# A message-passing layer on one core: 352 rows and 160 columns instead of 384 and 128, and loops of two bodies a round

## The chip, the cores and the metric

The kernel runs on one core of one Trainium2 chip. The metric is the device time of one execution in microseconds (us). A core has five engines that run at the same time: PE (TensorE, matrix products), DVE (VectorE), ACT (ScalarE), POOL (GpSimd) and SP (SyncE, which here only issues DMAs). A name with a q behind it (SPq, ACTq) is the engine's sequencer, which issues DMAs and handles registers and branches.

## What is computed

The input is 12,500 nodes of 64 numbers and 212,500 edges, sorted by destination, with 64 numbers each:

```python
h = jnp.maximum(_layernorm(x, axis=-1), 0.0)
msg = jax.nn.relu(jnp.concatenate([h[src], edge_attr_64], axis=1) @ W_pre + b_pre)
z_sum = segment_sum(msg, dst)            # per node; deg counts its edges
z = z_sum / jnp.maximum(deg, 1.0)[:, None]
h2 = jax.nn.relu(z @ W_up + b_up) + h
out = x + jnp.where(deg[:, None] > 0, h2, h)
```

## The kernel before

The edges are cut into 415 **chunks** of 512 and a short tail. A chunk is four **tiles** of 128 edges, and its 512 x 128 input block stands in one of ten ring buffers (`comb`, `RING = 10`): columns 64 to 127 of a tile are the edges' own numbers (one DMA of 128 KB for each chunk, issued by SP in `load_next_edges`, line 325), columns 0 to 63 are the rows `h[src]`, which have to be fetched by index from `h_table` in HBM. For each chunk PE transposes the four tiles (`turn`, line 655), DVE copies the result to `comb_t` (`evacuate`, line 1010), PE multiplies with `W_pre` (`multiply`, line 661), DVE takes the maximum with the bias (`message`, line 1016), and PE sums the messages by destination with a one-hot matrix (`sum_window`, line 685; the counts in `count_window`, line 696), which DVE adds to `acc` (`add_window`, line 1031). PE's order for chunk n is: turn n, count n, sum n-1, multiply n.

The chunks 0 to 14 are written out. The 400 others are 20 **bodies** of 20 chunks; u is the place of a chunk in its body (0 to 19), i the body (0 to 19). PE, DVE, ACT, SP and POOL have a loop of their own over the bodies, one body in a round. PE and DVE stop between body 9 and body 10 for the tail and some checks (`MIDDLE`). At u = 6 and 16 PE projects 300 finished nodes (`project`, lines 703 and 704), and at u = 8 and 18 DVE finishes 300 (`finish`, line 1056), for which SP loads and stores three more DMAs.

From body 1 on the rows `h[src]` come in three ways:

- **gathers**: POOL issues an indirect DMA for a tile (`gather`, line 495). A body has 80 tiles, and POOL gathers 76 of them;
- **rows**: the last tile (`ROW_J`) of the chunks at u = 3, 10 and 17 (`ROW_U`) is fetched row by row. The offsets of up to 28 rows come into registers with one TENSOR_LOAD (`load_offsets`, line 302), and each row is a DMA of 256 bytes (`fetch_rows`, line 310). Of the 128 rows of a tile SP issues 56 (`ROW_SP`), in small portions between its other DMAs: `SP_PARTS` gives each of the 20 chunks 8 rows, or 12, with eight TENSOR_LOADs in a body. The portions for a tile go out behind the edges of its own chunk and of the five or six chunks after it. ACT issues the other 72 (`fetch_tile`), with three TENSOR_LOADs, once PE has turned the chunk that was in the buffer;
- **columns**: for the last tile at u = 18 (`COL_U`) DVE copies 128 single columns of the transposed table of all nodes in SBUF (`copy_columns`, line 987; eight in each chunk from u = 2 to 17, with a TENSOR_LOAD for each eight in `load_places`, line 978). The table holds two nodes in a column, so `choose_half` (line 995) blanks the half of the other node, and `multiply_cols` multiplies the result `col_h` with `w_twice` (line 673).

What keeps the order around these: SP loads the edges of chunk n, and POOL gathers it, once PE has turned chunk n-10 (`wait_ge(turned, n - 9)`). PE waits in `turn` for the edges, the gathers and, at `ROW_U`, for all rows:

```python
if u in ROW_U:
    r = ROW_U.index(u)
    pe.wait_ge(rows_by_sp[r], ROW_BY_SP * i)
    pe.wait_ge(rows_by_act[r], ROW_BY_ACT * i)
turn(n, k % RING, uses, tiles)
```

Of the kernel before, what the change touches and what calls it, by code (L numbers as in the profile page):

```python
# [5 lines left out]
def gnn_kernel(nc, x, src, dst, edge, W_pre, b_pre, W_up, b_up, out):  # L6
# [5 lines left out]
    F = D + DE  # L12
# [25 lines left out]
    MIDDLE = BODIES // 2  # L38
    AT_MIDDLE = FIRST + SC * MIDDLE
    PAIRS = RAW // 2  # L40

# [6 lines left out]
    ROW_SP = 56  # L48
    ROW_LOAD = 28
    ROW_BY_SP, ROW_BY_ACT = 16 * ROW_SP, 16 * (P - ROW_SP)  # L50
# [26 lines left out]
    assert all(len(at) * COL_PART == P and at[-1] < u for at, u in zip(COL_AT, COL_U))  # L77
    assert len({(U + u) % RING for u in ROW_U + COL_U} | {U - 1, RING - 1}) == ROW_TILES + COL_TILES + 2

# [48 lines left out]
    half_table = nc.dram_tensor("half_table", [BODIES, COL_TILES * P], f32)  # L128
# [3 lines left out]
    with ExitStack() as ctx:  # L132
# [3 lines left out]
        def sem(name):  # L136
# [51 lines left out]
        row_src = acc[0:BODIES, 1, ZERO_PAST:ZERO_PAST + (ROW_TILES + COL_TILES) * CHUNK].bitcast(i32).rearrange(  # L188
            "i (r e) -> i r e", r=ROW_TILES + COL_TILES)
# [3 lines left out]
        col, col_h, col_half = ([sb(f"{name}{c}", [P, P]) for c in range(COL_TILES)] for name in ("col", "col_h", "col_half"))  # L193
        w_twice = sb("w_twice", [P, F])

        col_off, own_half = sb("col_off", [BODIES, COL_TILES * P], i32), sb("own_half", [P, 1])
# [25 lines left out]
        src_f, src_p, src_k, src_h = (t[0:BODIES, 0:COL_TILES * P] for t in (  # L222
            more_res[0][:, :, :].rearrange("p s f -> p (s f)"), xh, upd, more_xh[0][:, :, :].rearrange("p s f -> p (s f)")))
# [42 lines left out]
        col_half_in, cols_copied, col_h_made = ([sem(f"{name}{c}") for c in range(COL_TILES)]  # L266
                                                for name in ("col_half_in", "cols_copied", "col_h_made"))
# [48 lines left out]
        def _(sp):  # L316
# [35 lines left out]
            for c, u in enumerate(COL_U):  # L352
                sp.dma_start(row_src[:, ROW_TILES + c, :], body_chunks[:, u, :]).then_inc(row_src_in, 16)
# [863 lines left out]
```

## Time and profile before

| | |
|---|---|
| time, median of 3 runs | 2022.42 us (2018.38 to 2027.19) |
| the profiled execution | 2019.84 us, of which the span from first to last instruction is 2018.0 us |
| busy share of the span | PE 78%, POOL 75%, PE weight load 68%, DVE 57%, ACT 3% |
| granted TensorE clock, mean | 0.782 of full speed |
| chain that ended last | SPq 62%, issue 18%, PE 11%, DVE 4% |

A busy share counts an engine's work and not what its sequencer does: SP, which issues 3,192 rows, is never busy in this sense, nor is ACT while it issues its 4,104. The gap of POOL before each gather is sequencer time too ("issue"). The chain is followed back from the last instruction to what released each step.

### The profile page before, as it was taken

Reading aid. Unit: us, or ns where it says so; the run is one execution under the profiler, and the core shown is the slowest. Engines: PE = TensorE matmul, PEld = TensorE weight load, DVE = VectorE, ACT = ScalarE, POOL = GpSimd, SP = SyncE. Lnnn points to the kernel's source line nnn. Section 1 sums busy time; section 2 is a strip of 40 time slices with the busy share of each in tenths; the row PEclk is TensorE's granted clock in tenths of the full one; section 3 lists DMA queues with packets and bytes.
Section 4 is the critical chain, followed back from the end, with each engine's and each line's share of the span. In section 5 each row is a group of like instructions: output and inputs, shape, how many; then the busy total and the mean of one; then the engine's idle time right before and its main releaser. Section 6 shows DMA issues by size and latency. Waiting matters only on the chain.

```text
span 2018.0 us, 53064 instructions
## 1 busy us (share of the span) xinstructions
PE 1573.1 (78%) x10747; PEld 1373.3 (68%) x10747; DVE 1159.7 (57%) x4635; ACT 65.3 (3%) x120; POOL 1503.8 (75%) x1593
## 2 busy tenths in 40 slices
PE   1789888888787888878878886868787877768678
PEld 0678777777676777767667675757676766667567
DVE  7456646565555556555557464646474655555556
ACT  6320000000000000000000000000000000000000
POOL 7777777777777777777777777777777777777773
PEclk9799767777777868687778687867786877787788
DMA  6333333323332323332333333232323332323231
GB/s 184 73 65 67 65 61 60 64 60 63 60 63 60 68 58 65 60 64 57 63 60 64 62 63 61 59 64 60 61 62 63 60 64 57 64 60 65 58 68 35
DMA packets 383115, 130.73 MB, mean 65 GB/s; under 512 B 353509, under 2 KB 356227, under 8 KB 382675
## 3 DMA queue, kind: packets, MB, share of 16 engines
q1 hardware_dynamic: 323830, 74.59, 17.5%
q0 software_dynamic: 50720, 52.01, 13.4%
q14 instruction: 340, 2.79, 0.5%
q10 hardware_dynamic: 8208, 1.07, 0.3%
q8 instruction: 17, 0.28, 0.1%
HBM read 121.08 MB, written 6.41 MB: 63 GB/s over the span
## 4 chain that ended last, share of the span: by engine, by line
SPq 62%; issue 18%; PE 11%; DVE 4%; POOL 1%; DMA 1%; ACTq 1%; ACT 1%; DVEq 0%; POOLq 0%
SPq L310 37%; SPq L302 11%; SPq L325 10%; PE bank L685 4%; PE bank L661 4%; POOL comb L495 1%; PE bank L655 1%; ACTq L310 1%; ACT nodes L560 1%; SPq L321 1%; SPq L396 1%; SPq L386 1%; PE bank L696 1%; SPq L387 1%; DMA h_part<-h_table 1%
## 5 line engine op out<-in xcount | busy, mean ns | idle before, releaser
L495 POOL DMA_INDIRECT comb<-h_table,src_idx x1524 | 1443.3, 947 | 466.3 <-issue 453.8
L685 PE MATMUL bank<-onehot,msg 128*128 128x64 f32 x3320 | 568.1, 326 | 23.9 <-DVE msg L1016 6.4
L661 PE MATMUL bank<-w_pre,comb_t 128*128 128x128 f32 x3168 | 561.4, 333 | 4.3 <-ACT comb_t L583 4.3
L685 PEld LDWEIGHTS bank<-onehot,msg 128*128 128x128 f32 x3320 | 504.4, 232 | 68.5 <-DVE msg L1016 42.2
L661 PEld LDWEIGHTS bank<-w_pre,comb_t 128*128 128x128 f32 x3168 | 498.9, 239 | 4.4 <-issue 4.4
L655 PE MATMUL bank<-ident,comb 128*128 128x128 f32 x1660 | 328.1, 333 | 201.8 <-DMA comb<-h_table,src_idx 97.9
L1010 DVE COPY comb_t<-bank 128x512 f32<-128x512 f32 x400 | 274.7, 687 | 298.4 <-PE bank L655 291.2
L1016 DVE TENSOR_TENSOR msg<-bank,b_neg 128x512 f32<-128x512 f32 x415 | 286.3, 690 | 225.0 <-PE bank L661 204.8
L655 PEld LDWEIGHTS bank<-ident,comb 128*128 128x128 f32 x1660 | 247.2, 174 | 225.4 <-issue 193.7
L696 PE MATMUL bank<-onehot,ones_half 128*1 128x64 bf16 x1660 | 129.1, 205 | 147.5 <-DVE onehot L1003 93.4
L696 PEld LDWEIGHTS bank<-onehot,ones_half 128*1 128x1 bf16 x1660 | 67.6, 86 | 245.5 <-issue 221.4
L1003 DVE TENSOR_TENSOR onehot<-bank,rel_cols 128x256 f32<-128x256 f32 x415 | 175.2, 422 | 101.9 <-issue 84.4
L987 DVE COPY col<-nodes 128x1 f32 x2432 | 221.2, 147 | 5.7 <-issue 4.7
L1031 DVE TENSOR_TENSOR acc<-acc,bank 128x128 f32 x415 | 119.5, 288 | 133.6 <-PE bank L685 122.5
L704 PE MATMUL bank<-b_last,sums 1*75 1x65 f32 x320 | 61.6, 277 | 0.0
L703 PE MATMUL bank<-w_up,sums 128*75 128x65 f32 x320 | 60.4, 276 | 0.1
L1056 DVE TENSOR_TENSOR xh<-x_part,h_part 75x256 f32<-75x256 f32 x40 | 16.8, 419 | 68.4 <-DMA h_part<-h_table 68.4
L495 POOL DMA_INDIRECT comb<-in_x_dram,first_idx x40 | 39.6, 990 | 13.8 <-issue 11.9
L703 PEld LDWEIGHTS bank<-w_up,sums 128*75 128x75 f32 x320 | 40.1, 166 | 11.2 <-DVE sums L1052 1.2
L704 PEld LDWEIGHTS bank<-b_last,sums 1*75 1x75 f32 x320 | 37.5, 159 | 12.9
L673 PE MATMUL bank<-w_twice,col_h 128*128 128x128 f32 x38 | 12.8, 433 | 42.7 <-DVE col_h L995 42.7
L673 PEld LDWEIGHTS bank<-w_twice,col_h 128*128 128x128 f32 x38 | 8.0, 261 | 46.7 <-DVE col_h L995 46.5
(134 smaller groups left out, 313.3 us busy)
## 6 DMA issues: line engine op xcount, KB each, us to landing
comb<-h_table ACTq DMA_DIRECT2D x4104, 0.2 KB
comb<-in_edge_attr_dram SPq DMA_DIRECT2D x415, 128.0 KB
comb<-h_table SPq DMA_DIRECT2D x3192, 0.2 KB
comb<-h_table,src_idx POOLq DMA_INDIRECT x1524
x_part<-in_x_dram SPq DMA_DIRECT2D x40, 75.0 KB
h_part<-h_table SPq DMA_DIRECT2D x40, 75.0 KB
out_dram<-res SPq DMA_DIRECT2D x40, 75.0 KB
nodes<-in_x_dram SPq DMA_DIRECT2D x3, 768.0 KB, 10.1
```

Source lines behind the costliest of these rows:

```text
L302: offsets = nc.values_load_multi_w_load_instructions(bass.at_runtime_partition(row_off[0:1, r, first:past], i), engines=[kind], min_val=0, ...
L310: eng.dma_start(comb[slot][p:p + 1, ROW_J, 0:D].bitcast(mybir.dt.uint8), h_bytes[bass.ds(offsets[p], D * 4)].rearrange("(a b) -> a b", a=1 ...
L325: sp.dma_start(comb[k][:, :, D:F], edge_chunks[bass.ds(n, 1), :, :, :].rearrange("c p j f -> (c p) j f")).then_inc(edge_in[k], 16)
L495: pool.indirect_dma_start(out=comb[k][:, j, 0:D], out_offset=None, in_=table[:, :], in_offset=bass.IndirectOffsetOnAxis(ap=index[:, j:j + ...
L655: last = pe.transpose(ps_t[k % 2][:, j * P:(j + 1) * P], comb[k][:, j, :], ident[:, :])
L661: last = pe.matmul(ps_m[k % 2][:, j * F:(j + 1) * F], comb_t[k % 2][:, j, :], w_pre[:, :], start=True, stop=True)
L685: last = pe.matmul(ps_w[k % 2][:, 0:WIN], msg[k % 2][:, j, :], onehot[k % U][:, j, :], start=(j == 0), stop=(j == J - 1))
L696: pe.matmul(ps_w[k % 2][0:1, WIN:2 * WIN], ones_half[:, :], upper[:, j, 1::2], start=(j == 0), stop=(j == J - 1))
L987: copied = dve.tensor_copy(col[c][:, e:e + 1], node_cols[:, bass.ds(place, 1)])
L1003: dve.tensor_tensor(onehot[k % U][:, :, :], ps_iota.unsqueeze(1).broadcast_to([P, J, WIN]), rel.unsqueeze(2).broadcast_to([P, J, WIN]), AL ...
L1010: dve.tensor_copy(comb_t[k % 2][:, :, :], ps_t[k % 2][:, :].rearrange("p (j e) -> p j e", j=J)).then_inc(evacuated, 1)
L1016: dve.tensor_tensor(msg[k % 2][:, :, :], ps_m[k % 2][:, :].rearrange("p (j f) -> p j f", j=J), b_neg[:, :].unsqueeze(1).broadcast_to([P, J ...
```

## The change

Three things are changed together.

1. **Rows and columns.** The last tile at u = 17 becomes one of both kinds (`MIXED = 96`): its first 96 edges stay rows, the last 32 become columns. A body then has 128 + 128 + 96 = 352 rows and 32 + 128 = 160 columns. SP issues 48 rows of each tile, ACT 80, 80 and 48. POOL's 76 gathers stay. DVE's columns are spread anew: eight in each chunk from u = 0 to 14 and at 17 for the tile at u = 18, sixteen at u = 15 and 16 for the mixed one.
2. **The mixed tile's product.** `multiply_cols` makes the partitions 0 to 95 of the fourth tile with a product of their own, and the partitions 96 to 127 from edges and columns. The halves of both tiles come with one DMA (`HALF_AHEAD`), and the scratch tiles in which the columns' places are worked out are others.
3. **Loops.** The loops of SP, ACT, PE and DVE take two bodies in a round, one behind the other. The loop of POOL stays as it is. `MIDDLE` becomes 11, and body 11 of PE and DVE stands between two loops; ACT's body 1 stands ahead of its loop.

```diff
-    MIDDLE = BODIES // 2
+
+    MIDDLE = BODIES // 2 + 1
+    assert (MIDDLE - 1) % 2 == 0 and (BODIES - MIDDLE - 1) % 2 == 0
...
-    ROW_SP = 56
+    ROW_SP = 48
+    MIXED = 96
+    ROW_PAST = (P, P, MIXED)
     ROW_LOAD = 28
-    ROW_BY_SP, ROW_BY_ACT = 16 * ROW_SP, 16 * (P - ROW_SP)
+    ROW_BY_SP, ROW_BY_ACT = 16 * ROW_SP, [16 * (past - ROW_SP) for past in ROW_PAST]
...
-    COL_U = (18,)
-    COL_AT = (range(2, 18),)
-    COL_AHEAD = (7,)
-    COL_TILES, COL_LOAD = len(COL_U), 8
-    COL_PART = P // len(COL_AT[0])
...
+    COL_U = (ROW_U[-1], 18)
+    COL_LOAD = 8
+    COL_FIRST = (MIXED, 0)
+    COL_SIZE = [P - first for first in COL_FIRST]
+    COL_TILES, COL_ALL = len(COL_U), sum(COL_SIZE)
+    COL_PARTS = {u: [] for u in range(SC)}
+    for c, (chunks, loads) in enumerate((((15, 16), 2), ((*range(0, 15), 17), 1))):
+        for q in range(COL_SIZE[c] // COL_LOAD):
+            COL_PARTS[chunks[q // loads]].append((c, COL_FIRST[c] + COL_LOAD * q))
+        assert chunks[-1] < COL_U[c] and len(chunks) * loads * COL_LOAD == COL_SIZE[c]
...
+    HALF_AHEAD = 12
...
-    half_table = nc.dram_tensor("half_table", [BODIES, COL_TILES * P], f32)
+    half_table = nc.dram_tensor("half_table", [BODIES, COL_ALL], f32)
...
-        src_f, src_p, src_k, src_h = (t[0:BODIES, 0:COL_TILES * P] for t in (
-            more_res[0][:, :, :].rearrange("p s f -> p (s f)"), xh, upd, more_xh[0][:, :, :].rearrange("p s f -> p (s f)")))
+        src_h = sb("src_h", [BODIES, COL_ALL])
+        src_f = sums[0:BODIES, :, :].rearrange("i c n -> i (c n)")[:, 0:COL_ALL]
+        src_p = stats[0:BODIES, :, :].rearrange("i k s -> i (k s)")[:, 0:COL_ALL]
+        src_k = col_off[:, :].bitcast(f32)
...
-            def load_halves(i, c):
+            def load_halves(i):
 
                 if not isinstance(i, int) or i > 1:
-                    sp.wait_ge(col_h_made[c], i - 1)
+                    sp.wait_ge(col_h_made[COL_TILES - 1], i - 1)
                     sp.sem_inc(col_loads_begun, 1)
-                sp.dma_start(col_half[c][:, :], half_table[bass.ds(i, 1), c * P:(c + 1) * P].broadcast_to([P, P])
-                             ).then_inc(col_half_in[c], 16)
+                sp.dma_start(col_half[:, :], half_table[bass.ds(i, 1), :].broadcast_to([P, COL_ALL])).then_inc(col_half_in, 16)
...
-                        if u in COL_AHEAD and not first:
-                            load_halves(i, COL_AHEAD.index(u))
+                        if u == HALF_AHEAD and not first:
+                            load_halves(i)
...
             load_body(1)
-            with sp.Fori(2, BODIES) as i:
-                load_body(i)
+            with sp.Fori(1, BODIES // 2) as i:
+                load_body(2 * i)
+                load_body(2 * i + 1)
...
-                for first in range(ROW_SP, P, ROW_LOAD):
-                    past = min(first + ROW_LOAD, P)
+                for first in range(ROW_SP, ROW_PAST[r], ROW_LOAD):
+                    past = min(first + ROW_LOAD, ROW_PAST[r])
...
-            with act.Fori(1, BODIES) as i:
+            for r in range(ROW_TILES):
+                fetch_tile(1, r)
+            with act.Fori(1, BODIES // 2) as i:
                 for r in range(ROW_TILES):
-                    fetch_tile(i, r)
+                    fetch_tile(2 * i, r)
+                for r in range(ROW_TILES):
+                    fetch_tile(2 * i + 1, r)
...
-                o = ps_m[k % 2][:, ROW_J * F:J * F]
-                pe.matmul(o, comb_t[k % 2][D:F, ROW_J, :], w_pre[D:F, :], start=True, stop=False)
+
+                first = COL_FIRST[c]
+                if first:
+                    pe.matmul(ps_m[k % 2][0:first, ROW_J * F:J * F], comb_t[k % 2][:, ROW_J, 0:first], w_pre[:, :],
+                              start=True, stop=True)
+                o = ps_m[k % 2][first:P, ROW_J * F:J * F]
+                pe.matmul(o, comb_t[k % 2][D:F, ROW_J, first:P], w_pre[D:F, :], start=True, stop=False)
...
-            with pe.Fori(1, MIDDLE) as i:
-                body(i)
+            with pe.Fori(0, (MIDDLE - 1) // 2) as i:
+                body(2 * i + 1)
+                body(2 * i + 2)
...
-            with pe.Fori(MIDDLE, BODIES) as i:
-                body(i)
+            body(MIDDLE)
+            with pe.Fori((MIDDLE + 1) // 2, BODIES // 2) as i:
+                body(2 * i)
+                body(2 * i + 1)
...
-                for c, at in enumerate(COL_AT):
-                    if u in at:
-                        first = COL_PART * (u - at[0]) + COL_LOAD * part
-                        places = nc.values_load_multi_w_load_instructions(
-                            bass.at_runtime_partition(col_off[0:1, c * P + first:c * P + first + COL_LOAD], i),
-                            engines=[mybir.EngineType.DVE], min_val=0, max_val=PAIRS_OF_ROWS * P - 1,
-                            skip_runtime_bounds_check_because="the sources are nodes")[1]
-                        return [(c, e, place) for e, place in zip(range(first, first + COL_LOAD), places)]
-                return []
+                if part >= len(COL_PARTS[u]):
+                    return []
+                c, first = COL_PARTS[u][part]
+                at = sum(COL_SIZE[:c]) + first - COL_FIRST[c]
+                places = nc.values_load_multi_w_load_instructions(
+                    bass.at_runtime_partition(col_off[0:1, at:at + COL_LOAD], i),
+                    engines=[mybir.EngineType.DVE], min_val=0, max_val=PAIRS_OF_ROWS * P - 1,
+                    skip_runtime_bounds_check_because="the sources are nodes")[1]
+                return [(c, e, place) for e, place in zip(range(first, first + COL_LOAD), places)]
...
             def choose_half(i, c):
-                dve.wait_ge(col_half_in[c], 16 * i)
+                dve.wait_ge(col_half_in, 16 * i)
                 dve.sem_inc(halves_begun, 1)
                 dve.wait_ge(cols_copied[c], i)
-                dve.scalar_tensor_tensor(out=col_h[c][:, :], in0=col_half[c][:, :], scalar=own_half[:, 0:1], in1=col[c][:, :],
-                                         op0=ALU.is_equal, op1=ALU.mult).then_inc(col_h_made[c], 1)
+                at = sum(COL_SIZE[:c])
+                dve.scalar_tensor_tensor(out=col_h[c][:, :], in0=col_half[:, at:at + COL_SIZE[c]], scalar=own_half[:, 0:1],
+                                         in1=col[c][:, :], op0=ALU.is_equal, op1=ALU.mult).then_inc(col_h_made[c], 1)
...
-                with_cols = not isinstance(i, int)
+                with_cols = not (isinstance(i, int) and i == 0)
...
-                    for part in range(1, COL_PART // COL_LOAD if with_cols else 0):
+                    for part in range(1, len(COL_PARTS[u]) if with_cols else 0):
...
-            with dve.Fori(1, MIDDLE) as i:
-                body(i)
+            with dve.Fori(0, (MIDDLE - 1) // 2) as i:
+                body(2 * i + 1)
+                body(2 * i + 2)
```

## Rows read from the trace of the kernel before

**Rows 1.** The page: busy engines, and two parts of the chain that ended last

```profile
PE 1573.1 (78%) x10747; PEld 1373.3 (68%) x10747; DVE 1159.7 (57%) x4635; ACT 65.3 (3%) x120; POOL 1503.8 (75%) x1593
...
SPq 62%; issue 18%; PE 11%; DVE 4%; POOL 1%; DMA 1%; ACTq 1%; ACT 1%; DVEq 0%; POOLq 0%
```

**Rows 2.** Line 495, POOL's gathers: ns min/median/max, first and last start

```profile
L495 POOL DMA_INDIRECT comb<-h_table,src_idx x1524: 940/944/1242, 84.6 to 1991.6; - x191
...
  issue: 471.1, 1540
  PE bank L655: 11.3, 37
```

**Rows 3.** What PE waited for from 190 to 1000 us (us, times, longest)

```profile
PE bank L655 <- DMA comb<-h_table,src_idx: 89.0, 60, 3.6
PE bank L696 <- DVE onehot L1003: 26.4, 9, 3.6
PE bank L655 <- DMA comb<-h_table: 6.8, 4, 2.5
```

**Rows 4.** What PE waited for from 1100 to 1980 us

```profile
PE bank L655 <- DMA comb<-h_table: 79.8, 21, 9.0
```

**Rows 5.** SP's loop, line 449, over the whole execution

```profile
L449 SPq FUSED_REGOPS  x18: 64/67/73, 243.5 to 1892.0; - x18
```

**Rows 6.** The same line from 1000 to 1025 us: a branch, the next round

```profile
L449 SPq COMPARE_BRANCH  x1: 54/54/54, 1016.6 to 1016.6; - x1
L449 SPq FUSED_REGOPS  x1: 69/69/69, 1019.2 to 1019.2; - x1
```

**Rows 7.** Timeline of SP near the end: 28 rows (start us, us)

```profile
1988.61 8.97 SPq L310 DMA_DIRECT2D comb<-h_table  x28
```

**Rows 8.** Line 302 from 1136 to 1231 us, one body's loads of offsets

```profile
L302 ACTq TENSOR_LOAD <-row_off x9: 1240/1916/2117, 1142.2 to 1221.4; - x9
...
L302 SPq TENSOR_LOAD <-row_off x8: 917/1844/2088, 1147.9 to 1230.4; - x8
```

**Rows 9.** Timeline of ACT: 45 rows, one load among them

```profile
1702.93 17.09 ACTq L310 DMA_DIRECT2D comb<-h_table  x45
```

**Rows 10.** Timeline of POOL: a body's last gather, bodies 1, 4, 19

```profile
278.35 0.94 POOL L495 DMA_INDIRECT comb<-h_table,src_idx  x1 [0.30 <-issue]
...
563.98 0.94 POOL L495 DMA_INDIRECT comb<-h_table,src_idx  x1 [0.31 <-issue]
...
1991.63 0.94 POOL L495 DMA_INDIRECT comb<-h_table,src_idx  x1 [0.30 <-issue]
```

**Rows 11.** Timeline of DVE: evacuation of that chunk, the same bodies

```profile
286.66 0.68 DVE L1010 COPY comb_t<-bank 128x512 f32<-128x512 f32 x1
...
575.75 0.69 DVE L1010 COPY comb_t<-bank 128x512 f32<-128x512 f32 x1
...
2007.50 0.68 DVE L1010 COPY comb_t<-bank 128x512 f32<-128x512 f32 x1
```

**Rows 12.** Timeline of PE at the lower clock, 563 to 575 us

```profile
565.26 1.97 PE L685 MATMUL bank<-onehot,msg 128*128 128x64 f32 x8
567.02 2.02 PE L661 MATMUL bank<-w_pre,comb_t 128*128 128x128 f32 x8
...
571.88 1.59 PE L669 MATMUL bank<-w_pre,comb_t 128*128 128x128 f32 x6
573.41 0.79 PE L671 MATMUL bank<-w_pre,comb_t 64*128 64x128 f32 x2
```

**Rows 13.** Timeline of PE at full clock, 2003 to 2008 us

```profile
2007.64 1.10 PE L685 MATMUL bank<-onehot,msg 128*128 128x64 f32 x8
```

**Rows 14.** Three stretches, gathers alone: length, POOL busy (count), clock

```profile
86.00:184.00 98.00, 74.23 (x79) 0.94 0.34 68
190.00:1000.00 810.00, 612.64 (x648) 0.76 0.31 62
```

**Rows 15.** Line 987 from 190 to 1000 us: the column copies

```profile
L987 DVE COPY col<-nodes x1080: 134/145/156, 205.6 to 998.8; 128x1 f32 x180
```

**Rows 16.** Line 978 in the same stretch: loads of the columns' places

```profile
L978 DVEq TENSOR_LOAD <-col_off x136: 592/599/784, 204.5 to 999.3; - x136
```

More of the change, by code:

```diff
@@ L67, in gnn_kernel @@
     assert len(SP_PARTS) == SC and all((U + u) % RING not in (U - 1, RING - 1) for u in ROW_U)
-    COL_U = (18,)
-    COL_AT = (range(2, 18),)
-    COL_AHEAD = (7,)
-    COL_TILES, COL_LOAD = len(COL_U), 8
-    COL_PART = P // len(COL_AT[0])
-    assert all(len(at) * COL_PART == P and at[-1] < u for at, u in zip(COL_AT, COL_U))
-    assert len({(U + u) % RING for u in ROW_U + COL_U} | {U - 1, RING - 1}) == ROW_TILES + COL_TILES + 2
+    COL_U = (ROW_U[-1], 18)
[9 more added lines that the diff above has]
+    HALF_AHEAD = 12
+    assert len({(U + u) % RING for u in ROW_U + COL_U} | {U - 1, RING - 1}) == ROW_TILES + COL_TILES - 1 + 2
     NK = N // P
@@ L186, in gnn_kernel @@
         src_idx = [sb(f"src_idx{k}", [P, 2 * U, J], i32) for k in range(2)]
[L188 to L189 removed]
+        row_src = acc[0:BODIES, 1, ZERO_PAST:ZERO_PAST + (ROW_TILES + COL_TILES - 1) * CHUNK].bitcast(i32).rearrange(
+            "i (r e) -> i r e", r=ROW_TILES + COL_TILES - 1)
         row_off = sb("row_off", [BODIES, ROW_TILES, P], i32)
[L193 removed]
+        col, col_h = ([sb(f"{name}{c}", [P, size]) for c, size in enumerate(COL_SIZE)] for name in ("col", "col_h"))
+        col_half = sb("col_half", [P, COL_ALL])
         w_twice = sb("w_twice", [P, F])
[L196 removed]
+        col_off, own_half = sb("col_off", [BODIES, COL_ALL], i32), sb("own_half", [P, 1])
         onehot = [sb(f"onehot{k}", [P, J, WIN]) for k in range(U)]
@@ L265, in gnn_kernel @@
         col_off_made, half_table_stored = sem("col_off_made"), sem("half_table_stored")
-        col_half_in, cols_copied, col_h_made = ([sem(f"{name}{c}") for c in range(COL_TILES)]
-                                                for name in ("col_half_in", "cols_copied", "col_h_made"))
+        col_half_in = sem("col_half_in")
+        cols_copied, col_h_made = ([sem(f"{name}{c}") for c in range(COL_TILES)] for name in ("cols_copied", "col_h_made"))
         nodes_turned, nodes_swapped, w_twice_made = sem("nodes_turned"), sem("nodes_swapped"), sem("w_twice_made")
@@ L351, in _ @@
             sp.dma_start(row_src[:, 0:ROW_TILES, :], row_chunks).then_inc(row_src_in, 16)
-            for c, u in enumerate(COL_U):
+            for c, u in enumerate(COL_U[1:]):
                 sp.dma_start(row_src[:, ROW_TILES + c, :], body_chunks[:, u, :]).then_inc(row_src_in, 16)
@@ L1149, in _ @@
             dve.wait_ge(tail_added, 2)
-            with dve.Fori(MIDDLE, BODIES) as i:
-                body(i)
+            body(MIDDLE)
+            with dve.Fori((MIDDLE + 1) // 2, BODIES // 2) as i:
+                body(2 * i)
+                body(2 * i + 1)
             add_window(CHUNKS - 1, CHUNKS - 1, *load_bases(CHUNKS - 1, 1))
```

14 lines of the change are left out of this document (8 added, 6 removed).

## The prediction, made before the changed kernel was run

> **What bounds the kernel now.** I read the page's busy line and chain first [rows 1]. They disagree: PE is busiest, POOL next, and yet 62% of the chain is SPq. So I went to the engine that never waits. POOL's 1,524 gathers of the bodies run from 84.6 to 1991.6 us, which is 1907.0 / 1523 = 1.252 us each: 0.944 us of work and 0.30 us of issue before each. Of its idle time 471.1 us are issue and 11.3 us a wait for PE, in 37 pieces of at most 0.3 us [rows 2]. POOL is thus without a pause from the first body to the last, 76 x 1.252 = 95.2 us a body, and only fewer gathers could end it sooner. It ends at 1991.63 + 0.94 = 1992.57 [rows 10]; the span ends at 2018.0. What can be won lies in the 25.4 us behind that.
>
> The second view is PE's waits in two halves. Up to 1000 us PE waits 89.0 us for gathers and 6.8 for rows [rows 3]; from 1100 us on, it waits 79.8 us for rows [rows 4] and hardly for gathers. Something took the lead from POOL on the way. It is SP: its rounds begin from 243.5 to 1892.0 us, 17 periods of 97.0 us [rows 5], 1.8 us more than POOL's 95.2. SP's edges run far ahead at first, so this is hidden until the head start is used up; then its rows come late, and PE falls back by nearly 2 us in each body. In the bodies 11 to 19 the view of SP's waits lists none: it issues without a pause.
>
> The third view measures PE's **lag**: from the end of a body's last gather to DVE's evacuation of that chunk. Body 1: 286.66 - 279.29 = 7.4 us; body 4: 575.75 - 564.92 = 10.8; body 19: 2007.50 - 1992.57 = 14.9 [rows 10, 11]. Body 1 is the smallest and body 4 the largest of the bodies 1 to 8, and the mean of the eight is 8.7. (In between it is larger still: with no more edges behind them, the very last rows come sooner, and PE catches up a little.) From the last evacuation to the end are 2018.0 - 2007.5 = 10.5 us.
>
> **The change, part by part.**
>
> *POOL.* 76 gathers a body and its loop stay. Cost 0, and gain 0: it ends at 1992.6 again.
>
> *SP's rows.* 24 fewer a body. 28 rows take 8.97 us [rows 7], (8.97 - 0.23) / 27 = 0.32 us each, so 24 x 0.32 = 7.7 us. The portions need six loads of 24 offsets in place of eight of 8 to 28; at the median of 1.84 us [rows 8] two fewer are up to 3.7 us, and by registers (168 to 144) about 2; I take 2.6. A branch to the next round costs 1019.2 - 1016.6 = 2.6 us [rows 6], and every second one goes: 1.3 us a body. SP falls from 97.0 to 97.0 - 7.7 - 2.6 - 1.3 = 85.4 us, 9.8 below POOL's period. It keeps its head start, and the late rows of [rows 4] vanish. The one DMA for both halves in place of one for one costs nothing.
>
> *ACT's rows.* 45 rows with a load of some 1.95 us among them take 17.09 us [rows 9], so (17.09 - 1.95) / 44 = 0.34 us a row. A tile of 80 rows takes 27.5 us and three loads of at most 1.95 [rows 8], 33 us; it may start seven chunks after the one before, 7 x 95.2 / 20 = 33.3 us. That is tight and just holds; the tile of 48 takes 16.5 + 3.5 = 20 us. In all 86 us a body and half a branch, under 95.2. Its rows end 33 us after a buffer came free, and PE wants it ten chunks (48 us) after, so 15 us of cover are left.
>
> *DVE's columns.* 32 more a body, four groups of eight. A copy takes 0.145 us [rows 15] and a load of eight places 0.60 [rows 16]: at most 8 x 0.145 + 0.60 = 1.8 us a group, 7 us a body. DVE is busy 57% of the span [rows 1] and waits for PE otherwise, so I cost this at nothing; if that cover were gone, it would be 7 x 19 = 133 us. The two groups behind the messages of u = 15 and 16 can each hold up an evacuation by up to 1.8 us less PE's sum beside them, about 1; at u = 16 PE has the projection to do, and at u = 15 it waits for a gather.
>
> *The mixed tile.* PE does six products in place of four. At the lower clock (1.2 GHz) a pair of instructions takes about 0.5 us (1.53 us for three, from 571.88 to 573.41) [rows 12], so 1.0 us; at 2.4 GHz half of that. The wait for DVE's half of the columns is short, as `finish` doesn't fall on u = 17. I take 1.0 us, once a body, and as u = 17 is near the end of the last body, it counts once on the path; bounds 0 (hidden in waiting for the last gathers) and 2.
>
> *Loops.* PE waits 26.4 us in 9 pieces, 2.9 us each, for DVE's first one-hot of a round [rows 3]: DVE's branch. Every second goes, 27 us in all. But the lag they leave is used up within five or six chunks, since PE needs less than a chunk of POOL for one of its own; in the last body none of it is left. On the path: 0. Its bounds: 0 and 3 us.
>
> **The sum.** Without SP's lateness the last body looks like the bodies 1 to 8: PE in step with POOL, with a lag of 8.7 us at the last chunk. Why not less: waiting lowers the granted clock, from 2.4 to 1.2 GHz. A chunk's sum then takes 1.97 us instead of 1.10 [rows 12, 13], and the projection at u = 16 and the two short chunks of three gathers (u = 17, 18) leave PE behind in every one of these bodies. So 1992.6 + 8.7 (lag) + 1.0 (mixed tile) + 10.5 (rest) = 2012.8 us of span, 5.2 less than 2018.0. With the 1.84 us around the span it is 2014.6 against the profiled 2019.84, and with the factor 2022.42 / 2019.84 to the median of the runs, **2017 us**.
>
> **One rule that speaks against this change.** In the stretch from 86 to 184 us no column is copied and 79 gathers are busy for 74.23 us, 0.940 each; from 190 to 1000 us there are 1,080 copies, the first at 205.6, and 648 gathers of 612.64 us, 0.945 each [rows 14, 15]. So 1.67 copies cost a gather at most 5.8 ns, 3.5 ns a copy, and 608 more copies cost at most 2.1 us; I take 0 and keep 2.1 for the range. The Trainium skill (SBUF — State Buffer, "SBUF: two separate sides") says that a VectorE copy of fp32 from SBUF to SBUF locks GpSimd out of the shared port, so that it can't write the descriptors of its DMAs. By that rule each added copy would hold POOL up for its whole length. The trace does not agree for copies of a single element; the sum by the rule is the third rival below.
>
> **The rivals.**
>
> *SP's lateness was all there is (faster).* PE waits for a gather in 60 places [rows 3], and is then right behind it; for turning the chunk behind its landing I take 3 us as an estimate (0 is the bound). If the last body ended so, with the mixed tile hidden, the span would be 1992.6 + 3 + 10.5 = 2006.1 us, 2010.5 in the median, 0.6% less. For it: there is no branch ahead of body 19 any more. Against it: none of the eight bodies in step was below 7.4 at its last chunk. Chance 0.16.
>
> *Another queue takes SP's place (no gain).* ACT's tiles of 80 rows have 33.3 us and need 33. If rows cost ACT 0.40 us instead of 0.34, a tile takes 38 us, and yet a body (208 rows) only 83 + 14 = 97, 2 us over POOL's period. That gives back the old lag late in the kernel: 2020 to 2026. In ACT's favour: the 15 us of cover, and that its rate of today was measured beside SP's rows, which become fewer. Chance 0.12.
>
> *POOL is held up by the columns (slower).* 608 copies of 0.145 us [rows 15], and POOL gathers in 75% of the time [rows 1]: 608 x 0.145 x 0.75 = 66 us, so 2083. It makes the kernel slower by over 0.5% from (10 + 5) us / 608 = 25 ns for each copy on, seven times what the trace allows. The mechanism is the Trainium skill's rule above; its place would be the gap or the length of the gathers. Chance 0.03.
>
> *The change doesn't reach the end.* That DVE or PE with longer rounds come to a period over 95.2 us, with added work at u = 15 to 18 and the lower clock: 1 us (PE) and 2 us (DVE) a body against 89.0 us of waiting in nine bodies [rows 3], 10 a body. It would be 2020 to 2030. Chance 0.05.
>
> **How the numbers follow.** The forecast has 0.64, with its own range 2012 to 2022: the lag in step from 7.4 to 10.8, the bounds of the mixed tile, 2 us for gathers, and the spread of the runs, which were 2018.4 to 2027.2 with one kernel. 0.5% (10 us) is about what a measurement of this kernel can tell from no change, and 5 us are half of that. Faster by over 0.5% (below 2012.3) takes the first rival and a little of the forecast: 0.20. Slower (over 2032.5) takes the third and a little of the fourth: 0.05. The rest, 0.75, is the same. The range for 8 in 10 reaches to 2007 for the first rival and to 2025 for the second.
>
> **What the profile after would show.** The gathers last 0.944 us with 0.30 before each, and the last begins near 1991.6: if it begins later by 10 us or more, a column costs POOL something. PE's waits after 1100 us are for gathers, as in [rows 3], and rows cost it below 10 us in all; if they stay at 50 or more, ask whether SP's period fell (to near 95.2, with waits for PE in it) or ACT is late. DVE's wait for `h_part` before line 1056, which grew as SP fell back, shrinks. The lag at the last chunk is 8 to 11 us. PE waits for the one-hot in 9 or 10 places, not 19. What would make me wrong: a POOL whose pace hangs on the rows' DMAs, which no stretch with rows and without columns shows.

## The result, and the profile of the changed kernel

The changed kernel takes 2013.01 us (median of 18 runs, 2006.46 to 2018.76) against 2022.26 for the kernel before (18 runs, 2017.14 to 2027.19): a ratio of 0.9961 with a 95% interval of 0.995 to 0.9971, 9 us less. That is inside the 0.5% that the prediction counts as the same, 4 us under the forecast of 2017 and inside its range. The 18 runs are not spread evenly: ten lie from 2006.5 to 2013.3, eight from 2017.4 to 2018.8, and none between. The profiled execution took 2010.95 us (span 2008.8) against 2019.84 (span 2018.0).

The page of the changed kernel, for [rows 1]: busy engines, and two parts of the chain that ended last.

```profile
PE 1661.0 (83%) x10823; PEld 1427.3 (71%) x10823; DVE 1224.7 (61%) x5263; ACT 65.3 (3%) x120; POOL 1502.1 (75%) x1593
...
POOL 55%; issue 20%; PE 15%; DVE 4%; DMA 3%; ACT 1%; POOLq 1%; DVEq 1%; SPq 0%
```

SPq has gone from 62% of the chain to 0. The chain now runs through POOL, the engine that hardly paused before either. Its gathers (min/median/max ns, first and last start), for [rows 2]:

```profile
L509 POOL DMA_INDIRECT comb<-h_table,src_idx x1524: 940/944/1234, 85.3 to 1991.1; - x191
...
  issue: 470.5, 1542
  PE bank L673: 12.2, 40
```

POOL begins its last gather 0.5 us sooner than before; it neither gained nor lost. What PE waited for from 190 to 1000 us, for [rows 3]:

```profile
PE bank L673 <- DMA comb<-h_table,src_idx: 83.8, 59, 2.9
PE bank L719 <- DVE onehot L1032: 9.1, 7, 2.3
...
PE bank L673 <- DMA comb<-h_table: 5.3, 1, 5.3
```

and from 1100 to 1980 us, for [rows 4]:

```profile
PE bank L673 <- DMA comb<-h_table,src_idx: 88.8, 60, 3.4
PE bank L719 <- DVE onehot L1032: 8.3, 8, 2.0
```

The two halves now look alike. The 79.8 us of waiting for rows are gone, and 88.8 us of waiting for gathers stand in their place: PE is in step with POOL to the end. DVE's wait for `h_part`, 68.4 us in all before, is gone from its list as well. The next two views are SP's rounds, two bodies each, for [rows 5] (FUSED_REGOPS is the first instruction of a round), and what SP waited for from 1100 to 1980 us:

```profile
L462 SPq FUSED_REGOPS  x9: 73/74/83, 243.0 to 1767.0; - x9
```

```profile
SPq L339 <- PE bank L673: 97.0, 48, 11.7
```

(1767.0 - 243.0) / 16 = 95.25 us a body, POOL's own period, and of it 97.0 / 880 x 95.25 = 10.5 us are now waiting for PE. SP's own work is thus 84.8 us a body; the forecast was 85.4.

The end of the kernel, for [rows 10, 11]: POOL's last gather, and DVE's evacuation of that chunk.

```profile
1991.08 0.94 POOL L509 DMA_INDIRECT comb<-h_table,src_idx  x1 [0.30 <-issue]
```

```profile
1994.59 0.68 DVE L1039 COPY comb_t<-bank 128x512 f32<-128x512 f32 x1
```

The lag of body 19 is 1994.59 - 1992.02 = 2.6 us, where 9.7 were forecast (8.7 and the mixed tile's 1.0). From there to the end are 2008.8 - 1994.59 = 14.2 us, where 10.5 were forecast. PE's clock in the last stretches (length, PE busy and instructions, granted clock, DMA share, GB/s), and three rows of its timeline: a sum, the last wait ahead of the last chunk, and a multiplication:

```profile
1981.00:1987.00 6.00, 5.89 (x51) 1.00 0.17 31
1987.00:1992.00 5.00, 5.00 (x42) 1.00 0.15 27
1992.00:1997.00 5.00, 3.91 (x26) 0.83 0.11 22
1997.00:2003.00 6.00, 6.00 (x26) 0.50 0.00 0
```

```profile
1986.71 1.10 PE L708 MATMUL bank<-onehot,msg 128*128 128x64 f32 x8
...
1993.45 0.49 PE L696 MATMUL bank<-w_twice,col_h 128*128 128x128 f32 x2 [0.95 <-DVE col_h L1024]
...
1996.03 2.02 PE L679 MATMUL bank<-w_pre,comb_t 128*128 128x128 f32 x8
```

PE ran the last projection and the two short chunks at 2.4 GHz (1.00) and waited 0.95 us for DVE's half of the columns. It turned the last chunk at 1993.78 without a wait for its gathers, and had 1.2 GHz (0.50) from 1997 us on. Against before: POOL -0.5, the lag 14.9 to 2.6 (-12.3), the rest 10.5 to 14.2 (+3.7): together 9.1 of the 9.2 us by which the span fell.

### The profile page after: what moved, and what is told of

Its sections match the earlier page's. It is cut to its first block, busy times and chain, and to the rows that moved or that the text cites. A ratio compares the mean times of both kernels' runs of the same rounds, so it can differ in the third digit from the quotient of the medians.

```text
span 2008.8 us, 53106 instructions
## 1 busy us (share of the span) xinstructions
PE 1661.0 (83%) x10823; PEld 1427.3 (71%) x10823; DVE 1224.7 (61%) x5263; ACT 65.3 (3%) x120; POOL 1502.1 (75%) x1593
## 4 chain that ended last, share of the span: by engine, by line
POOL 55%; issue 20%; PE 15%; DVE 4%; DMA 3%; ACT 1%; POOLq 1%; DVEq 1%; SPq 0%
POOL comb L509 55%; PE bank L708 5%; PE bank L679 4%; DMA comb<-h_table,src_idx 3%; PE bank L673 2%; PE bank L727 1%; PE bank L726 1%; ACT nodes L574 1%; PE bank L719 1%; DVE msg L1045 1%; DVE stats L862 1%; PE bank L687 1%; POOLq L535 0%; PE bank L696 0%; DVE onehot L1032 0%
## 5 line engine op out<-in xcount | busy, mean ns | idle before, releaser
L708 PE MATMUL bank<-onehot,msg 128*128 128x64 f32 x3320 | 583.3, 332 | 17.5 <-DVE msg L1045 8.5
L708 PEld LDWEIGHTS bank<-onehot,msg 128*128 128x128 f32 x3320 | 518.7, 238 | 59.5 <-DVE msg L1045 29.1
L679 PE MATMUL bank<-w_pre,comb_t 128*128 128x128 f32 x3016 | 542.8, 337 | 4.4 <-ACT comb_t L597 4.2
L673 PE MATMUL bank<-ident,comb 128*128 128x128 f32 x1660 | 337.4, 340 | 218.7 <-DMA comb<-h_table,src_idx 191.1
L679 PEld LDWEIGHTS bank<-w_pre,comb_t 128*128 128x128 f32 x3016 | 482.2, 243 | 4.7 <-issue 4.4
L1015 DVE COPY col<-nodes 128x1 f32 x3040 | 282.4, 148 | 13.4 <-issue 9.6
L727 PE MATMUL bank<-b_last,sums 1*75 1x65 f32 x320 | 67.7, 301 | 0.0
L726 PE MATMUL bank<-w_up,sums 128*75 128x65 f32 x320 | 66.4, 300 | 0.1
L726 PEld LDWEIGHTS bank<-w_up,sums 128*75 128x75 f32 x320 | 45.6, 186 | 12.6 <-DVE sums L1081 1.5
L687 PE MATMUL bank<-w_pre,comb_t 128*128 128x128 f32 x228 | 52.1, 390 | 0.0
L687 PEld LDWEIGHTS bank<-w_pre,comb_t 128*128 128x128 f32 x228 | 45.4, 289 | 0.0
L696 PE MATMUL bank<-w_twice,col_h 128*32 128x128 f32 (+1 forms) x76 | 24.0, 413 | 8.8 <-DVE col_h L1024 8.8
```

Of the source, the lines that this page charges most:

```text
L673: last = pe.transpose(ps_t[k % 2][:, j * P:(j + 1) * P], comb[k][:, j, :], ident[:, :])
L679: last = pe.matmul(ps_m[k % 2][:, j * F:(j + 1) * F], comb_t[k % 2][:, j, :], w_pre[:, :], start=True, stop=True)
L708: last = pe.matmul(ps_w[k % 2][:, 0:WIN], msg[k % 2][:, j, :], onehot[k % U][:, j, :], start=(j == 0), stop=(j == J - 1))
L726: pe.matmul(o, own[:, 0, q, :], w_up[:, :], start=True, stop=False)
L727: last = pe.matmul(o, own[0:rows, 1, q, :], b_last[0:rows, :], start=False, stop=True)
L1015: copied = dve.tensor_copy(col[c][:, at:at + 1], node_cols[:, bass.ds(place, 1)])
```

## The experiments

The theory after the result: POOL sets the pace at 95.2 us a body; SP no longer takes the lead from it; what is left at the end, lag and rest, hangs in good part on the clock that PE is granted there. The rivals: the loops and not the rows did it; the columns hold POOL; ACT is now nearly the bound.

**The rows and columns alone.** All four loops go back to one body a round, and the middle to body 10.

```diff
-            with sp.Fori(1, BODIES // 2) as i:
-                load_body(2 * i)
-                load_body(2 * i + 1)
+            with sp.Fori(2, BODIES) as i:
+                load_body(i)
...
```

> The changed kernel with its loops of one body a round, as before. Theory 1 (PE in step with POOL because SP is no longer late): SP's period is 97.0 less 7.7 and 2.6, so about 87 us, PE's waits after 1100 us are for gathers, and the time is that of the changed kernel within 0.2%, 2010 to 2016. Theory 2 (the longer rounds brought the gain, since PE loses about 3 us a round at the branch): the time is that of the kernel before, 2022, within 0.15%.

Measured: 2017.26 us (12 runs, 2011.59 to 2023.23), ratio 0.9984 (0.9968 to 1.0). PE's waits from 1100 to 1980 us:

```profile
PE bank L667 <- DMA comb<-h_table,src_idx: 98.1, 69, 3.2
PE bank L713 <- DVE onehot L1023: 27.0, 9, 3.3
```

Waits for rows are gone from the list as in the changed kernel, so SP is no longer late. Yet the median gained little: it lies above the 2010 to 2016 of theory 1, and nearer to what theory 2 expected. The kernel was run once more, with a profile of its own.

> The kernel with the rows and columns of the change and loops of one body, which gave a ratio of 0.9984 (0.9968 to 1.0) where the whole change gave 0.9961 (0.995 to 0.9971), though its trace showed the same lag of 2.7 us at the last chunk. If the two do the same thing, a second measurement comes out near 0.996 and the two intervals meet; if the shorter rounds cost it half of the gain, it comes out at 0.998 again.

Measured: 2019.38 us (12 runs, 2013.46 to 2022.18), ratio 0.9988 (0.9975 to 1.0), so it is 0.998 again and not 0.996. The two profiles of this one kernel have spans of 2009.8 and 2017.1 us. DVE's last evacuation and PE's last two stretches, first profile:

```profile
1995.43 0.68 DVE L1030 COPY comb_t<-bank 128x512 f32<-128x512 f32 x1
```

```profile
1985.00:1995.00 10.00, 9.02 (x72) 1.00 0.14 29
1995.00:2008.00 13.00, 10.46 (x51) 0.55 0.05 10
```

and second profile:

```profile
2002.05 0.69 DVE L1030 COPY comb_t<-bank 128x512 f32<-128x512 f32 x1 [0.16 <-PE bank L667]
```

```profile
1985.00:1995.00 10.00, 10.00 (x47) 0.50 0.11 20
1995.00:2008.00 13.00, 13.00 (x60) 0.50 0.03 6
```

POOL's last gather ended at 1992.75 in the first and 1990.84 in the second, so the lag is 2.7 us in the one and 11.2 in the other, and the rest 14.4 and 15.1. The rest of what PE does there is the same, and its granted clock is not: 1.00 in the one and 0.50 in the other. One kernel thus has a last body with the short lag of the first rival in one execution, and with a lag of the forecast's kind in another. The two endings are 9.2 us apart (17.1 and 26.3), the two groups of run times above some 7 us from middle to middle. Whether each group is one ending isn't shown, as only profiled executions show theirs.

This also bears on why the median gained little. The kernel before, with its late rows, needed 14.9 + 10.5 = 25.4 us behind its last gather, with PE at full clock in nearly all of it; the second profile, without late rows, needs 11.2 + 15.1 = 26.3. With PE at 1.2 GHz at the end, being in step with POOL won nothing.

**The loops alone.** The kernel before, with two bodies a round on the four engines; 384 rows and 128 columns stay.

```diff
-            with sp.Fori(2, BODIES) as i:
-                load_body(i)
+            with sp.Fori(1, BODIES // 2) as i:
+                load_body(2 * i)
+                load_body(2 * i + 1)
...
```

> The kernel before with loops of two bodies a round and body 11 between them, rows and columns as before (384 and 128). Theory 1: SP's period falls only by half a branch, 97.0 less 1.3 is 95.7 us against POOL's 95.2. It then loses 0.5 us a body in place of 1.8, about 10 us in all, and its head start of 35 us in the first bodies lasts to the end: rows stay in time, and this alone gives 2008 to 2016. Theory 2 gives about the same, so what tells is PE's wait for rows after 1100 us: below 15 us by theory 1, and as before (79.8 us) with a gain all the same by theory 2. If SP does not speed up at all, the time stays at 2022 and both parts of the change are needed for nothing here.

Measured: 2013.6 us (8 runs, 2009.55 to 2016.58), ratio 0.9959 (0.9943 to 0.9975). SP's rounds, and PE's waits from 1100 to 1980 us:

```profile
L449 SPq FUSED_REGOPS  x9: 68/74/83, 242.8 to 1778.7; - x9
```

```profile
PE bank L660 <- DMA comb<-h_table,src_idx: 84.5, 47, 3.5
PE bank L678 <- DVE col_h L1003: 22.4, 8, 6.8
PE bank L660 <- DMA comb<-h_table: 19.2, 9, 3.1
```

SP now takes (1778.7 - 242.8) / 16 = 96.0 us a body, only 1.0 less than before, and that is enough to cut PE's waits for rows from 79.8 to 19.2 us. The whole gain in time is there with the loops alone. The excess of SP over POOL fell from 1.8 to 0.8 us a body, 34 to 15 us over 19 bodies. In the kernel before, the lag grows without a break only from body 9 on (8.1 at body 7, 9.7 at 8, 11.8 at 9, 27.4 at 18), so the head start covered some 8 x 1.8 = 14 us, as an estimate, and not the 35 us that the expectation names. That is nearly all of the 15 us that are left. The 10.3 us a body of rows and loads that the forecast set against SP bought nothing more in time.

The profiled execution reached its 2008.6 us of span in another way than the changed kernel: POOL's last gather ended at 1995.40, 2.8 us later than before, DVE's last evacuation began at 1998.50 (a lag of 3.1 us), and from there to the end were 10.1 us, with PE at full clock but for its last instructions. Why POOL was later isn't known.

**48 rows on SP, 80 on ACT, in the kernel before.**

```diff
-    ROW_SP = 56
+    ROW_SP = 48
```

> The kernel before with one number changed: SP issues 48 rows of each tile and ACT 80, no columns added. SP is relieved exactly as in the change. If SP alone was the late queue, the gain of the change shows (2010 to 2016). My sum says that ACT becomes the bound instead: three tiles of 80 rows at 0.34 us and 5.7 us of loads are 33 us each, and with a branch 102 us a body against POOL's 95.2, so POOL is held up once ACT is late: 2090 to 2125, over 3% slower, with POOL waiting for PE and PE for rows.

Measured: 2114.05 us (4 runs), ratio 1.0454 (1.0431 to 1.0476), as expected. ACT's loop:

```profile
L619 ACTq FUSED_REGOPS  x19: 50/50/56, 174.3 to 1991.5; - x19
```

(1991.5 - 174.3) / 18 = 100.96 us a body: with three tiles of 80 rows (240) ACT takes the lead from POOL by 5.7 us in each body. Moving rows from SP to ACT alone is no way out. The mixed tile has to take ACT's share down to 208.

**40 rows on SP, 88 on ACT, in the changed kernel.**

```diff
-    ROW_SP = 48
+    ROW_SP = 40
```

> The changed kernel with 40 rows of each row tile on SP and 88, 88 and 56 on ACT in place of 48 and 80, 80, 48. By my rates ACT needs 0.34 us a row and 1.95 us a load: 36 + 36 + 23 + 1.3 = 96 us a body, 0.8 us over POOL's period, against a cover of 15 us: it is late only at the very end, or not at all, and the time stays within 0.3% of the changed kernel, 2008 to 2020. If rows cost ACT more than that (0.40 us), 107 us a body come out, POOL is held up, and the time is 2100 or more, as with 80 rows in all three tiles (2114).

Measured: 2049.54 us (4 runs), ratio 1.0135 (1.0107 to 1.0163). The expectation was wrong. ACT's loop:

```profile
L635 ACTq FUSED_REGOPS  x9: 59/59/59, 268.6 to 1821.9; - x9
```

(1821.9 - 268.6) / 16 = 97.1 us a body, 1.9 over POOL. I had overlooked that 88 rows need a fourth load of offsets: 190 loads in 19 bodies where the changed kernel has 152, so 10 a body for 8, with a median of 1.95 us. 232 x 0.34 + 10 x 1.95 = 98.4 us is an upper bound, as the fourth load of a tile fetches only four offsets and is among the shortest (0.52 us). POOL's last gather began at 1993.0, hardly later; it was PE that fell behind, to a lag of 40 us at the last chunk. In the changed kernel, ACT still pauses. Its timeline in one body shows the last rows ahead of the pause and the first behind it:

```profile
1427.91 1.96 ACTq L324 DMA_DIRECT2D comb<-h_table  x6
...
1441.63 2.57 ACTq L324 DMA_DIRECT2D comb<-h_table  x8
```

1441.63 - 1429.87 = 11.8 us, of which a load takes some 1.9, where 95.2 - 86 = 9 us were forecast to be free. At the same place one body later the gap is only 1530.85 - 1525.98 = 4.9 us, the load included. So the rival "another queue takes SP's place" didn't come about, but ACT had some 10 us to spare at this place in one body and 3 in the next.

**Each column copied twice.** A second copy of each column into a tile that nothing reads.

```diff
+                    dve.tensor_copy(twice[c][:, at:at + 1], node_cols[:, bass.ds(place, 1)])
```

> The changed kernel, with each of the 160 column copies of a body made twice (the first into a scratch tile): 3,040 copies of one column more, and no other engine gets more work. By my price (at most 3.5 ns of POOL for each copy) POOL's gathers last 0.945 to 0.955 us and POOL ends at most 11 us later than the 1992.0 of the changed kernel. If a copy locks GpSimd out for its length, 3,040 x 0.145 x 0.75 = 330 us: POOL ends near 2320. DVE gets 160 x 0.09 to 0.145 = 14 to 23 us more a body; it is busy 58 of 95 us, so it stays under POOL's period, though the lag of PE may grow by some us: 2010 to 2035 in all.

Measured: 2015.25 us (10 runs, 2007.93 to 2022.8), ratio 0.9967 (0.9951 to 0.9984). POOL's gathers:

```profile
L510 POOL DMA_INDIRECT comb<-h_table,src_idx x1524: 940/944/1232, 84.4 to 1990.8; - x191
```

3,040 more copies, five times what the change added, and POOL's last gather begins 0.3 us sooner than in the changed kernel. The rival in which columns hold POOL would have made it later by 3,040 x 0.148 x 0.75 = 337 us. The copies overlap one another, so a milder form of it goes by DVE's busy time, which rose by 1341.6 - 1224.7 = 116.9 us: 88 us. Neither shows. The Trainium skill (SBUF — State Buffer, "SBUF: two separate sides") speaks of an exclusive lock between VectorE and GpSimd; for copies of 128 x 1 beside gathers this trace shows none (0.944 us a gather with and without the added copies).

This execution has a third kind of ending. DVE's last evacuation, PE's wait for DVE's half of the columns, and PE's last but one stretch:

```profile
1995.33 0.68 DVE L1041 COPY comb_t<-bank 128x512 f32<-128x512 f32 x1
```

```profile
1994.19 0.49 PE L697 MATMUL bank<-w_twice,col_h 128*128 128x128 f32 x2 [1.30 <-DVE col_h L1026]
```

```profile
1990.00:2000.00 10.00, 8.56 (x68) 1.00 0.08 17
```

The lag is 1995.33 - 1991.72 = 3.6 us, and the rest 2005.8 - 1995.33 = 10.5 us: the ending of the first rival in both of its terms. PE waited longer here than in the changed kernel (1.30 us against 0.95) and kept 2.4 GHz all the same. A wait of this size thus doesn't decide which clock the last stretch gets; what does is open.

**One gather fewer.** POOL leaves out the fourth gather at u = 5, and PE doesn't wait for it; nothing takes its place.

```diff
-                               ROW_J if with_rows and u in ROW_U + COL_U else J)
+                               ROW_J if with_rows and u in ROW_U + COL_U + (5,) else J)
...
```

> The changed kernel without POOL's fourth gather at u = 5: of that tile the rows of h are left out (the block keeps what stood in the buffer), so the output is not the reference's. Nothing takes its place on another engine. If POOL alone sets the pace in the changed kernel and PE, DVE, SP and ACT have room, the time falls by 19 x 1.25 = 24 us, to 1989. If another chain is as long as POOL's period of 95.2 us (PE at its mixed clock, or ACT), it falls by less than 12 us, and PE's waits for gathers shrink to nothing while POOL waits for PE.

Measured: 1988.95 us (4 runs), ratio 0.9832 (0.981 to 0.9854), 24 us below the changed kernel, and 19 x 1.25 = 24. The last gather begins at 1968.9, 22.2 us sooner. This shows that POOL sets the time: nothing else stood in the way of some 24 us.

**PE kept busy.** Four more products of constants, into a bank that a later chunk overwrites, after each chunk of the bodies 1 to 19; and then only at u = 17 to 19 of the bodies 13, 15, 17 and 19.

```diff
+                    if not first:
+                        for j in range(4):
+                            pe.matmul(ps_t[k % 2][:, 0:P], ident[:, :], w_pre[:, :], start=True, stop=True)
```

> The changed kernel with four products more of constants on PE after each chunk of the bodies 1 to 19 (1,520 products; nobody reads them). They take 1.1 us a chunk at 2.4 GHz and 2.0 at 1.2. If PE's clock falls because PE waits, it now falls less often: granted clock over 0.85 in the mean, a sum of 1.10 us in most chunks and in the last stretch, where the changed kernel had 1.97. The end after the last evacuation then takes 10.5 us again in place of 14.2, and the time is 2008 to 2014. If the clock falls for another reason, PE has 20 x 2.0 = 40 us a body more to do on top of its 80 of 95: it becomes the bound, at 110 us a body and 2250 or more.

> The same products only after the chunks u = 17 to 19 of the bodies 13, 15, 17 and 19, the last ones of the program among them. If waiting lowers the clock, the last stretch runs at 2.4 GHz: 10.5 to 11.5 us from the last evacuation to the end in place of 14.2, but up to 3 us more of lag at the last chunk, as the products stand in its way: within 3 us of the changed kernel either way, 2009 to 2015. If the end takes 14 us again with the products there, the clock does not hang on PE's waiting.

Measured: 2013.76 us (7 runs), ratio 0.996 (0.9944 to 0.9976), and 2013.9 us (8 runs), ratio 0.9964 (0.9947 to 0.998). The mean granted clock rose from 0.765 to 0.921 in the first, so in the mean the clock follows how busy PE is kept. But the last evacuation was at 2004.66 and 2003.92, lags of 9.8 and 11.3 us, which fits that the added products stand in PE's own way just where it has short chunks to catch up in. The rest was 12.2 and 12.7 us with PE at full clock, above the 10.5 to 11.5 expected; four of the added products stand in it, 0.9 us. Clock bought with work is no gain here. It isn't bought for certain either: in the second kernel PE was busy without a pause from 1985 to 1995 us and had 0.50 all the while.

**Three tiles with columns.** A third tile at u = 12, 288 columns and 75 gathers a body; first with loads of eight places, two groups a chunk, then with loads of sixteen, one a chunk.

```diff
-    COL_U = (ROW_U[-1], 18)
-    COL_LOAD = 8
-    COL_FIRST = (MIXED, 0)
+    COL_U = (ROW_U[-1], 18, 12)
+    COL_LOAD = 16
+    COL_FIRST = (MIXED, 0, 0)
...
-    for c, (chunks, loads) in enumerate((((15, 16), 2), ((*range(0, 15), 17), 1))):
+    for c, (chunks, loads) in enumerate((((15, 16), 1), ((*range(8, 15), 17), 1), (range(0, 8), 1))):
...
```

> The changed kernel with a third tile of columns (at u = 12): POOL gathers 75 tiles a body in place of 76, DVE copies 288 columns in place of 160, in two groups of eight in each chunk from 0 to 17. If POOL alone sets the pace and DVE still has room: 19 gathers of 1.25 us fewer, 24 us less than the changed kernel, about 1989. If DVE's 16 more groups of 1.3 to 1.8 us a body (21 to 29 us on top of a DVE that is busy 58 of 95 us, and in the way of the evacuations) make the chain of PE and DVE longer than 94 us a body, POOL waits for PE and the time is 2020 to 2150.

> The kernel with three column tiles and 75 gathers a body again (288 columns), but with the places of sixteen columns loaded at once: one load and sixteen copies in each chunk from u = 0 to 17, all ahead of the window's addition, and no second load behind the message. With two groups a chunk the kernel took 2052.9, while twice the copies without more loads cost the changed kernel nothing measurable. If it was the second load and its place behind the message that made the chain of PE and DVE too long, this one keeps step with POOL and gains 19 x 1.25 = 24 us on the changed kernel: 1985 to 1996. If it was the number of columns, it stays over 2030.

Measured: 2052.9 us (6 runs, 2035.25 to 2076.06; the four shortest have a median of 2044.5), ratio 1.0155 (1.0111 to 1.0199); and 2005.26 us (6 runs, 2000.62 to 2012.76), ratio 0.9917 (0.9893 to 0.9941), the fastest kernel that computes everything. In the second, POOL's last gather begins at 1967.1, 24 us sooner. But the last evacuation is at 1994.89, a lag of 27 us. PE's waits from 1100 to 1980 us:

```profile
PE bank L719 <- DVE acc L1060: 92.0, 89, 3.4
PE bank L696 <- DVE col_h L1024: 19.6, 15, 1.8
```

No gather stands among its large waits any more; PE and DVE wait for each other, and that chain is now just slower than POOL's 75 x 1.25 = 93.9 us. The two kernels differ in the loads of places, two of eight or one of sixteen a chunk, and in where the second eight copies stand: behind the message in the first kernel, with the others ahead of the window's addition in the second. Together that made 48 us between the medians, or 39 by the four shortest runs. The loads by themselves, first kernel and second:

```profile
L1006 DVEq TENSOR_LOAD <-col_off x684: 592/605/844, 193.2 to 2010.1; - x171
```

```profile
L1006 DVEq TENSOR_LOAD <-col_off x342: 1094/1115/1342, 192.9 to 1983.6; - x171
```

Two loads of eight take 2 x 0.605 = 1.21 us, one of sixteen 1.115. The load alone saves 0.095 us a chunk, 342 x 0.095 = 32 us if all of it were on the path. How much the load did and how much the place of the copies wasn't taken apart.

**The columns behind the window.** The same kernel, with the load of places put ahead of the evacuation, and the copies behind the sum of the chunk before.

```diff
+                    columns = load_places(i, u, 0) if with_cols else []
                     evacuate(n, k)
...
-                    columns = load_places(i, u, 0) if with_cols else []
...
-                    copy_columns(columns)
                     add_window(n - 1, k - 1, bases[u])
+                    copy_columns(columns)
```

> The kernel with three column tiles, 75 gathers a body and one load of sixteen places a chunk (2005.3), with two lines of DVE moved: the places are loaded ahead of the evacuation, and the sixteen copies stand behind the window's addition, for which PE waited 85 to 89 us in each half of the trace. If that order is what keeps PE 27 us behind POOL at the end, the lag falls to about 10 us, PE waits for gathers again, and the time to 1986 to 1994. If the copies are in the way wherever they stand (now ahead of the message), it stays at 2000 to 2012.

Measured: 2070.26 us (6 runs, 2048.7 to 2076.31), ratio 1.021 (1.0168 to 1.0251), where 1986 to 1994 was expected, or 2000 to 2012 if the order doesn't matter. PE's waits from 1100 to 1980 us:

```profile
PE bank L708 <- DVE msg L1045: 82.4, 88, 2.1
PE bank L679 <- DVE comb_t L1039: 19.6, 70, 0.6
```

The wait for `acc` was gone, and one of about the same size for the message took its place: in both of the places tried, the next thing that PE needs comes behind the 16 copies. The waits don't account for the 65 us by which this kernel is slower than the one before it. Those show in PE's busy time, 1675.4 us against 1605.5, at a mean granted clock of 0.784 against 0.803 in the profiled executions. Why the new order costs that isn't shown.

## Why the prediction was right, and where it missed

- **POOL sets the pace, and isn't touched.** Right: the last gather began at 1991.1 as against 1991.6 before, and one gather fewer a body took 24 us.
- **SP took the lead, and falls out.** Right as to the wait: none for rows after 1100 us, SP's work 84.8 us a body against 85.4 forecast. That this alone brings the time didn't hold: the rows and columns alone do the same to SP and bring 0.1 to 0.2%.
- **ACT stays under POOL.** Right, with some 10 us to spare at one place in one body and 3 in the next, where 9 a body were forecast; eight more rows per tile with a fourth load undo it. (The sum for a tile, 27.5 + 3 x 1.95, is 33.4 us, not 33, and so no longer under the 33.3 us that it may take.)
- **The columns cost nothing.** Right, for POOL with five times as many, and for DVE with 32 more a body. With 16 a chunk DVE does hold PE up.
- **The loops: 0 on the path.** This step missed, as far as credit goes. The forecast put 10.3 of SP's 11.6 us on rows and loads and 1.3 on the branch. The loops alone give 0.9959, the rows and columns alone 0.9984 and 0.9988. SP only had to lose about 1 us a body. PE's waits for the one-hot were to be found in 9 or 10 places in place of 19; in the two stretches they went from 9 and 9 places to 7 and 8, but from 52.9 us to 17.4, more than the 27 us forecast. Why the rows and columns without the loops give less is open in part: their profiles show no wait for rows, 27.0 us of waits for the one-hot in place of 8.3, and two endings, of which the longer wins nothing on the kernel before. How much of the loops' gain is SP's branch and how much PE's and DVE's wasn't taken apart.
- **The mixed tile, 1.0 us.** About right at the lower clock: in the second profile of the rows and columns alone its two added pairs began 0.56 us apart. Whether it was hidden at 2.4 GHz isn't shown.
- **A lag of 8.7 at the last chunk.** Right for the bodies in step (the bodies 1 to 18 run from 3.8 to 11.7, mean 9.3, with the mixed tile in it, against 9.7), wrong for the profiled last body: 2.6. The argument "none of the eight bodies was below 7.4" was drawn from too few: the changed kernel has bodies of 3.8 and 4.9, and the rows and columns alone one of 2.9.
- **The rest, 10.5 us.** Mis-sized: 14.2, and 15.1 in the other ending. It was taken from an ending at 2.4 GHz [rows 13], and set behind a lag that the forecast itself explained by 1.2 GHz. The second profile of the rows and columns alone shows what such a lag goes with: 11.2 and then 15.1. In the changed kernel the clock fell only behind the short lag. With a lag of 3 and this rest the first rival would have had a span of 2009.8, and 2008.8 was measured; its own 2006.1 isn't out of reach either, as the loops alone (3.1 and 10.1) and the copies made twice (3.6 and 10.5, span 2005.8) show. The two misses, -7.1 and +3.7, partly cancel, and that is luck.

In sum, what the forecast said of POOL, SP and ACT held up to the last body. Of the end it had neither term right in the profiled execution, and the profiles of these kernels show at least three endings: short lag and full clock, short lag and low clock, long lag and low clock. The median, 2013.0, lies between the middles of the two groups of run times.

## What to carry to other kernels

Find the engine that never pauses, and measure the others by their lag behind it; only what is late against it at the end can be won. A queue that is slower by 1 or 2% a round hurts only once its head start is used up, so relief of half its excess can do away with most of the waits for it (79.8 to 19.2 us here); and before shifting its work to another queue, count the loads that come with the work, not only the transfers. For a last stage, look at more than one execution: its clock can differ from run to run, and with it several microseconds. And don't add a term taken at one clock to a term taken at the other.

## What the runs showed of the hardware

- The same kernel ended with PE at a granted clock of 1.00 from 1985 to 1995 us in one execution and 0.50 in another, with gathers at the same pace; the spans were 2009.8 and 2017.1 us.
- PE at 83% busy had a mean clock of 0.765; kept busy through its waits, 0.921. The Trainium skill (TensorE: Matmul & The Clock Gate, "HAM oscillation — how this bites in real kernels") describes such a swing between the two levels behind waits for DMAs, and in the mean these traces agree (0.765 and 0.921). For the last stretch they don't settle it: a wait of 0.95 us was followed by 0.50, and one of 1.30 us by 1.00.
- 3,040 added copies of 128 x 1 on DVE left the median gather at 944 ns and POOL's pace unchanged.
- A load of 8 places took 0.60 us [rows 16] and one of 16 places 1.115 us. Sixteen copies overlap and took 1.2 to 2.0 us in DVE's timeline, less than 16 x 0.148 = 2.4 us. Where load and copies stand in DVE's order moved the kernel by 65 us (2005.26 to 2070.26).
